# Attention kernel: cross attention's values in four runs per head, eight x-row buffers, an earlier accumulator copy

## The chip, the cores and the metric

One NeuronCore of a Trainium2 chip runs the whole program in one launch. The metric is device time in microseconds (us). The kernel before took 3008.78 us as the median of three runs (3000.91, 3008.78 and 3014.29).

## What is computed

Four sequences of 1024 rows and 512 features pass through a transformer block with causal self attention, cross attention over a context of 1024 rows, and an MLP; a last, plain attention over the same context is added. Sixteen heads of 32 features, float32 throughout. Cut to what matters here:

```python
def _mha(x, kv, Wq, Wk, Wv, mask, causal):
    Q = einsum('bsd,hdk->bhsk', x, Wq) * m;  K = einsum('bsd,hdk->bhsk', kv, Wk) * m
    V = einsum('bsd,hdk->bhsk', kv, Wv) * m
    energy = einsum('bhsk,bhtk->bhst', Q, K)        # keys beyond `lengths` get -inf
    score = softmax(energy / sqrt(dk), axis=-1)      # causal only in the first attention
    return einsum('bhst,bhtk->bhsk', score, V) * m
x1 = layernorm(x + _mha(x, x, W1..., mask0, causal=True))
x2 = layernorm(x1 + _mha(x1, context, W2..., mask1, causal=False))
x3 = layernorm(x2 + fc2(relu(fc1(x2))))
out = x3 + softmax(x3 @ context.T) @ context
```

## The kernel before

The program is a chain of six stages with a barrier between them: `project` (features of the self attention), `attend` with `causal=True` (its tiles are named self_...), `norm_project` (first layer norm and the features of cross attention, tiles proj_...), `attend` with `causal=False` (cross_...), `mlp`, and `attend_context` (last_...). The change touches `attend`, which is built twice, and `norm_project`.

**`attend`** handles 64 heads (4 sequences by 16) one after the other. In a head, with its 1024 queries and 1024 keys in eight tiles each of 128:

- TensorE makes the energies twice. `max_tiles` (matmuls of L567) writes an energy tile of 128 queries by 1024 keys to one of two wide PSUM buffers `mx`, and VectorE reduces it to the row maxima (`reduce_tiles`, L768; the buffer is free when `mx_read` counts). `turn_max` (L574) transposes the eight columns of maxima, VectorE splits them (`max_rows`, L774 and L776), and two DMAs put them as rows under the queries of the next head.
- `exp_block` (L584) writes the energies again, transposed (128 keys by 512 queries, maxima subtracted), to a ring of three PSUM banks `et`. ScalarE takes the exponentials into the weights in SBUF (`exps`, L698). A full head has 16 such blocks, two to a key tile; block m waits until the exponentials of block m-3 are done.
- `values` (L601, through `quarters`) multiplies a key tile's weights with the head's values into the one PSUM bank `acc`: four matmuls, each for 32 columns of the array and 256 queries, each stored as two instructions, so eight to a key tile. `sums` adds the softmax's denominators in the same way, with ones for the values. In the causal case GpSimd cuts the triangle and adds tiles in pairs; in the full case it adds tiles 1 to 7 in two chains (`add_link`, L737, five additions to a head), and the sums take tile 0 and the two chains.
- ScalarE copies `acc` to SBUF (`copy_acc`, L704), which frees `acc` for the next head (`acc_copied`), and SyncE's queue stores it.

TensorE's order is written out by hand. For the full case (`full_head`) it is four steps of (max tile of head n+1, two energy blocks of head n), then `values(n-1, 1)` (key tiles 4 to 7 and the sums over both chains), `turn_max(n+1)`, then four steps of (max tile of head n+2, two energy blocks of head n), then `values(n, 0)` (key tiles 0 to 3 and the sum over tile 0). `HALVES` is the number of `values` calls per head, `TILES` says which key tiles each takes, and `half_end[h]` is the number of exponentials behind which its tiles are complete: 8 and 16 in the full case, 5 and 9 of 9 in the causal one.

ScalarE's order is its own: the exponentials of head n in block order, with the copy of head n-1 put in ahead of block `half_end[0] + 2`, which is block 10 of 16 in the full case and block 7 of 9 in the causal one.

**`norm_project`** loads rows of x by tiles of 128 into R = 7 buffers `x{i}`, each with z (attention's result) in one of RZ = 4 buffers `z{i}`, normalises them in place and stores them. `load_tile` (L900) waits for the buffer's earlier tile to be stored, transposed and summed (only from tile R on), and for z's buffer with `wait(sp, y_done, n - RZ + 1)`. At the start SyncE's queue holds tiles 0 and 1, the gains, the first weights (`load_w(0)`), tiles 2 to R-1, the constants `sel` and `iota`, the second weights (`load_w(1)`), and then a loop over tiles that stores tile c, its mask, and loads tile c+R.

Of the kernel before, what the change touches and what calls it, by code (L numbers as in the profile page):

```python
# [49 lines left out]
def wait(eng, sem, value):  # L50

    if isinstance(value, int) and value <= 0:
        return
    eng.wait_ge(sem, value)
# [11 lines left out]
def f32(ap):  # L66
    return ap.bitcast(F32)
# [314 lines left out]
def attend(nc, stage, causal, ident, tri, scr, z_t, den):  # L382
# [2 lines left out]

    HEADS = GROUPS * HPG
    RING = 4
    HALVES = 2
    E_BANKS = 3
    READY = 3  # L390
    TURN = NC
    EARLY = ((0, 1), (2, 3), (7,)) if causal else ((0,), (1,), (2,), (3,))
    LATE = ((6,), (5,), (4,)) if causal else ((4,), (5,), (6,), (7,))
    TILES = ((0, 1, 7, 4), (2, 6, 3, 5)) if causal else ((0, 1, 2, 3), (4, 5, 6, 7))
    CHAINS = ((1, 3, 5, 7), (2, 4, 6))
    LINKS = NC - 1 - len(CHAINS)
    PAIRS = NC // 2
# [17 lines left out]
    BLOCKS = key_blocks()  # L415
    NE = len(BLOCKS)
    written = {i: max(k for k, (_, _, parts) in enumerate(BLOCKS) if any(p[0] == i for p in parts)) + 1 for i in range(NC)}
    half_end = [max(written[i] for i in TILES[h]) for h in range(HALVES)]
    CUTS = tuple(i for half in TILES for i in half)

# [5 lines left out]
    def from_tile(i):  # L426

        return lambda j: not causal or j >= i
# [5 lines left out]
    with ExitStack() as ctx:  # L434
# [65 lines left out]
        def weights(n, i, a, z):  # L500

            buffer, first = home(i)
            return pt[n % 2][buffer][:, a - first:z - first]
# [4 lines left out]
        def _(sp):  # L508
# [3 lines left out]
            def load(n):  # L512
# [6 lines left out]
                sp.dma_start(f32(kst[u][3 * DK:K_MAX, :]), len_mask[n, :].unsqueeze(0)).then_inc(qk_in[u], 16)  # L519
                wait(sp, av_done, HALVES * (n - 3))  # L520
                sp.dma_start(vst[u][:, :], v_heads[n, :, :]).then_inc(v_in[u], 16)
# [37 lines left out]
        def _(pe):  # L559
# [11 lines left out]
            def turn_max(n):  # L571

                pe.wait_ge(mx_read, number[n, TURN])
                pe.transpose(turned(n), shift[n % 2][:, :], ident[:, :]).then_inc(mx_done, 1)  # L574
# [14 lines left out]
            def quarters(at, lhs, rhs, present, start):  # L589


                last = None
                for r in range(HPG):
                    j = query_blocks(r)
                    halves = [a for a in range(2) if present(j[a])]
                    if not halves:
                        continue
                    lo, hi = halves[0], halves[-1]
                    blocks = rhs(j[lo] * P, (j[hi] + 1) * P).rearrange("p (j s) -> p j s", s=P)
                    dst = acc[r * DK:(r + 1) * DK, at + lo * P:at + (hi + 1) * P].rearrange("p (a s) -> p a s", s=P)  # L600
                    last = pe.matmul(dst, lhs, blocks[:, ::j[1] - j[0], :], start=start, stop=False,  # L601
                                     tile_position=(0, r * DK), skip_group_check=True)
                return last

            def sums(rhs, present):

                return quarters(2 * P, ones[:, :], rhs, present, False)

            def pair_sum(n, p):

                pe.wait_ge(sum_done, PAIRS * n + p + 1)
                sums(lambda a, z: weights(n, 2 * p, a, z), lambda j: j == 2 * p)
                return sums(lambda a, z: pair[n % 2][p][:, a:z], lambda j: j > 2 * p)

            def values(n, h):

                if h == 0:
                    pe.wait_ge(v_in[n % RING], 16 * (n // RING + 1))
                    wait(pe, acc_copied, n)
                pe.wait_ge(exp_done, NE * n + half_end[h])  # L620
                if causal:
                    pe.wait_ge(cut_done, NC * n + NC // HALVES * (h + 1))
                for i in TILES[h]:
                    last = quarters(0, vst[n % RING][:, i * DK:(i + 1) * DK], lambda a, z: weights(n, i, a, z),
                                    from_tile(i), i == 0)
                if causal:
                    for p in range(1, PAIRS) if h else range(1):
                        last = pair_sum(n, p)
                elif h == 0:
                    last = sums(lambda a, z: weights(n, 0, a, z), from_tile(0))  # L630
                else:
                    pe.wait_ge(sum_done, LINKS * (n + 1))
                    for c in range(2):
                        last = sums(lambda a, z: chain[n % 2][c][:, a:z], from_tile(0))
                last.then_inc(av_done, 1)
# [24 lines left out]
            def full_head(n):  # L660

                for x in range(4):
                    max_tiles(n + 1, LATE[x])
                    exp_block(n, 2 * x)
                    exp_block(n, 2 * x + 1)
                if n:
                    values(n - 1, 1)
                if n + 1 < HEADS:
                    turn_max(n + 1)
                for x in range(4):  # L670
                    max_tiles(n + 2, EARLY[x])
                    exp_block(n, 8 + 2 * x)
                    exp_block(n, 9 + 2 * x)
                values(n, 0)

            pe.wait_ge(ready, READY)
            for group in EARLY + LATE:
# [4 lines left out]
            for n in range(HEADS):  # L682
                if causal:
                    causal_head(n)
                else:
                    full_head(n)
            values(HEADS - 1, 1)

        @block.scalar
        def _(act):  # L690
            def exps(n, k):
                m = NE * n + k
                buffer, at, parts = BLOCKS[k]
                width = sum(z - a for _, a, z in parts)
                if k == 0:
                    wait(act, av_done, HALVES * (n - 1))
                act.wait_ge(et_done, m + 1)
                act.activation(pt[n % 2][buffer][:, at:at + width], et[m % E_BANKS][:, 0:width], ACT.Exp, scale=SCALE)\  # L698
                   .then_inc(exp_done, 1)

            def copy_acc(n):
                act.wait_ge(av_done, HALVES * (n + 1))
                wait(act, z_out[n % 2], 16 * (HPG + 1) * (n // 2))
                act.activation(acc_sb[n % 2][:, :], acc[:, :], ACT.Copy).then_inc(acc_copied, 1)  # L704

            act.wait_ge(ready, READY)
            for n in range(HEADS):
                for k in range(NE):
                    if k == half_end[0] + 2 and n:
                        copy_acc(n - 1)  # L710
                    exps(n, k)
            copy_acc(HEADS - 1)

        @block.gpsimd
        def _(pool):
# [26 lines left out]
            for n in range(HEADS):  # L742
                if causal:
                    for i in TILES[0]:
                        cut(n, i)
                    add_pair(n, 0)
                    for i in TILES[1]:
                        cut(n, i)
# [78 lines left out]
def norm_project(nc, stage, ident, x_rows, z_t, den, g_row, b_row, keep0, keep1, x1_rows, key_mask, kv_src,  # L827
# [3 lines left out]
    q_split, k_split, v_heads, len_mask = scr  # L831
    with ExitStack() as ctx:
        s = Space(nc, ctx, stage)
        R, RZ = 7, 4
        STEPS = 12
        BLOCKS = 2 * STEPS
        weights = (wq, wk, wv)
# [15 lines left out]
        x = [s.sb(f"x{i}", [P, D]) for i in range(R)]  # L853
# [1282 lines left out]
```

## Time and profile before

| what | value |
|---|---|
| median of three runs | 3008.78 us |
| the profiled execution | 3008.03 us |
| span of its instructions | 3006.3 us |
| busy: PE, PEld, VectorE, ScalarE, GpSimd | 91%, 66%, 61%, 43%, 51% |
| mean granted TensorE clock | 0.946 |
| self attention, about | 336 to 892 us |
| `norm_project`, about | 893 to 1340 us |
| cross attention, about | 1357 to 2250 us |

PE is the matmul side of TensorE and PEld its loading of weights. Matmuls are pipelined, so that one's recorded time overlaps the next one's: PE at 99% doesn't say that it never waits. What it does cost is read from the starts of successive groups.

### The profile page before, as it was taken

How to read it: one execution, taken by the hardware profiler on the slowest of the kernel's cores; microseconds unless marked ns; L12 is line 12 of the kernel's file. 1: busy time of each engine (PE TensorE's matmuls, PEld its weight loads, DVE VectorE, ACT ScalarE, POOL GpSimd, SP SyncE). 2: the span in 40 equal slices, each digit the busy share in tenths (PEclk: the TensorE clock that was granted, in tenths of full speed). 3: DMA queues.
4: the chain of work that ended last, by engine and by line, in shares of the span. 5: the costliest groups of instructions: out<-in, count | busy, mean ns of one | idle time of the engine just before them, and what ended most of it. 6: DMA issues, size and time to landing. Idle time of an engine off the chain costs nothing. (4 is left out here: it accounts for less than half of the span.)

```text
span 3006.3 us, 53378 instructions
## 1 busy us (share of the span) xinstructions
PE 2740.2 (91%) x20496; PEld 1987.2 (66%) x20496; DVE 1823.6 (61%) x3098; ACT 1279.8 (43%) x2497; POOL 1525.9 (51%) x1420
## 2 busy tenths in 40 slices
PE   7999799999982899969999999999985999699999
PEld 6888577777761677755555555555544777578777
DVE  6432577777745656427776666777647887443543
ACT  1212356565642334315666666666652333122222
POOL 0000488888875444307888888888883444000000
PEclk9999799999995899989999999999996999899999
DMA  6553444444437889733222232322314331412211
GB/s 250 215 197 141 129 126 122 128 127 126 122 92 161 200 203 230 203 109 82 74 79 79 73 86 73 83 75 77 81 37 137 99 98 39 154 43 98 98 35 36
DMA packets 215197, 346.98 MB, mean 115 GB/s; under 512 B 37760, under 2 KB 122368, under 8 KB 214944
## 3 DMA queue, kind: packets, MB, share of 16 engines
q1 hardware_dynamic: 214944, 343.56, 39.4%
q8 instruction: 164, 2.69, 0.4%
q14 instruction: 89, 0.73, 0.1%
HBM read 215.48 MB, written 126.89 MB: 114 GB/s over the span
## 5 line engine op out<-in xcount | busy, mean ns | idle before, releaser
L698 ACT ACTIVATE cross_weights<-cross_et 128x512 f32<-128x512 f32 x1024 | 532.2, 616 | 365.7 <-PE cross_et L584 362.8
L768 DVE TENSOR_REDUCE cross_shift<-cross_mx 128x1 f32<-128x1024 f32 x512 | 590.3, 1210 | 140.8 <-PE cross_mx L567 140.7
L737 POOL TENSOR_TENSOR cross_chain<-cross_chain,cross_weights 128x1024 f32<-128x1024 f32 x192 | 456.1, 2409 | 0.0
L764 DVE CUSTOM_DVE_ANT_0 self_mx<-self_mx,self_tri 128x128 f32<-128x128 f32 (+7 forms) x512 | 374.9, 777 | 69.6 <-PE self_mx L567 65.5
L698 ACT ACTIVATE self_weights<-self_et 128x512 f32<-128x512 f32 x576 | 304.3, 609 | 254.4 <-PE self_et L584 254.4
L737 POOL TENSOR_TENSOR cross_chain<-cross_weights 128x1024 f32<-128x1024 f32 x128 | 311.9, 2437 | 145.8 <-ACT cross_weights L698 145.8
L567 PE MATMUL cross_mx<-cross_k_stack,cross_q_stack 97*128 97x512 f32 x1024 | 360.6, 435 | 21.9 <-DMA cross_k_stack<-len_mask 20.1
L584 PE MATMUL cross_et<-cross_q_stack,cross_k_stack 99*128 99x512 f32 x1024 | 350.9, 414 | 5.8 <-ACT cross_weights L698 1.7
L727 POOL TENSOR_TENSOR self_pair<-self_weights 128x896 f32<-128x896 f32 (+3 forms) x256 | 328.8, 1309 | 0.0
L584 PEld LDWEIGHTS cross_et<-cross_q_stack,cross_k_stack 99*128 99x128 f32 x1024 | 193.0, 189 | 116.0 <-ACT cross_weights L698 77.8
L601 PE MATMUL cross_acc<-cross_weights,cross_v 128*32 128x256 f32 x4096 | 248.6, 383 | 0.0
L567 PEld LDWEIGHTS cross_mx<-cross_k_stack,cross_q_stack 97*128 97x128 f32 x1024 | 166.6, 192 | 117.9 <-DVE cross_shift L768 48.0
L567 PE MATMUL self_mx<-self_k_stack,self_q_stack 97*128 97x512 f32 (+3 forms) x768 | 227.1, 378 | 19.1 <-DMA self_k_stack<-len_mask 17.2
L584 PE MATMUL self_et<-self_q_stack,self_k_stack 99*128 99x512 f32 (+3 forms) x768 | 208.1, 363 | 0.7 <-ACT self_weights L698 0.7
L720 POOL TENSOR_SCALAR_AFFINE_SELECT self_weights<-self_weights 128x128 f32<-128x128 f32 x512 | 137.9, 293 | 112.1 <-ACT self_weights L698 112.0
L601 PEld LDWEIGHTS cross_acc<-cross_weights,cross_v 128*32 128x32 f32 x4096 | 120.4, 110 | 105.4 <-ACT cross_weights L698 22.2
L567 PEld LDWEIGHTS self_mx<-self_k_stack,self_q_stack 97*128 97x128 f32 x768 | 128.5, 194 | 70.4 <-DVE self_shift L764 19.3
L740 POOL MEMSET self_k_stack<- 32x1024 f32 x4 | 3.6, 946 | 314.7 <-POOLq L95 314.7
L601 PE MATMUL self_acc<-self_weights,self_v 128*32 128x128 f32 (+1 forms) x3328 | 152.1, 319 | 1.1 <-ACT self_acc_sb L704 1.1
L584 PEld LDWEIGHTS self_et<-self_q_stack,self_k_stack 99*128 99x128 f32 x768 | 131.4, 191 | 21.6 <-ACT self_weights L698 1.6
L601 PEld LDWEIGHTS self_acc<-self_weights,self_v 128*32 128x32 f32 x3328 | 106.3, 110 | 51.4 <-issue 25.3
L1627 POOL TENSOR_TENSOR mlp_rs<-mlp_rs,mlp_half 128x1 f32<-128x1 f32 x64 | 37.7, 589 | 182.1 <-DVE mlp_rs L1546 157.5
(240 smaller groups left out, 4848.3 us busy)
## 6 DMA issues: line engine op xcount, KB each, us to landing
self_k_stack<-k_split SPq DMA_DIRECT2D x192, 128.0 KB
self_q_stack<-q_split SPq DMA_DIRECT2D x192, 128.0 KB
cross_k_stack<-k_split SPq DMA_DIRECT2D x192, 128.0 KB
cross_q_stack<-q_split SPq DMA_DIRECT2D x192, 128.0 KB
proj_raw<-in_xt SPq DMA_DIRECT2D x16, 1024.0 KB, 8.4
v_heads<-proj_v_batch SPq DMA_DIRECT2D x8, 2048.0 KB, 8.7
q_split<-proj_stage0hi SPq DMA_DIRECT2D x16, 512.0 KB, 3.4
q_split<-proj_stage0lo SPq DMA_DIRECT2D x16, 512.0 KB, 4.3
```

The lines of the kernel that those rows point to most:

```text
L567: last = pe.matmul(scores(n, j, a, z), qst[n % RING][0:K_MAX, j * P:(j + 1) * P], kst[n % RING][0:K_MAX, a:z], start=True, stop=True)
L584: last = pe.matmul(et[m % E_BANKS][:, at:at + z - a], kst[n % RING][0:K_EXP, i * P:(i + 1) * P], qst[n % RING][0:K_EXP, a:z], start=True, ...
L601: last = pe.matmul(dst, lhs, blocks[:, ::j[1] - j[0], :], start=start, stop=False, tile_position=(0, r * DK), skip_group_check=True)
L698: act.activation(pt[n % 2][buffer][:, at:at + width], et[m % E_BANKS][:, 0:width], ACT.Exp, scale=SCALE)\
L720: pool.affine_select(out=part, in_=part, pattern=[[1, P]], compare_op=ALU.is_ge, fill=0.0, base=0, channel_multiplier=-1).then_inc(cut_don ...
L727: pool.tensor_tensor(pair[n % 2][p][:, a:], weights(n, 2 * p, a, S), weights(n, 2 * p + 1, a, S), ALU.add).then_inc(sum_done, 1)
L737: pool.tensor_tensor(chain[n % 2][c][:, :], so_far[:, :], pt[n % 2][i][:, :], ALU.add).then_inc(sum_done, 1)
L740: pool.memset(f32(kst[i][3 * DK:P, :]), 1.0).then_inc(k_ones, 1)
L764: dve.tensor_tensor_reduce(out=scores(n, j, 0, end), in0=scores(n, j, 0, end), in1=tri_sb[:, S - end:S], scale=-1.0, scalar=3e38, op0=ALU.add,
L768: dve.tensor_reduce(out, scores(n, j, 0, S), AX.X, ALU.max, negate=True).then_inc(mx_read, 1)
L1627: pool.tensor_tensor(rs[k][t][:, 1:2], rs[k][t][:, 0:1], half[:, :], ALU.pow).then_inc(rstd_done[k], 1)
```

## The change

In the full case the values of a head go out in four calls of two key tiles each. The first two stand behind the second and the fourth step of the head's second half, the other two behind the second and the fourth step of the next head's first half. The sum over tile 0 goes with the second call, those over the chains with the fourth. The copy of `acc` goes ahead of block `half_end[HALVES // 2 - 1]`: block 8 in the full case; in the causal case, whose runs stay two, block 5. In `norm_project` R becomes 8, so tile 7's loads stand ahead of the constants and `load_w(1)`.

```diff
@@ attend
-    HALVES = 2
+    HALVES = 2 if causal else 4
-    TILES = ((0, 1, 7, 4), (2, 6, 3, 5)) if causal else ((0, 1, 2, 3), (4, 5, 6, 7))
+    TILES = ((0, 1, 7, 4), (2, 6, 3, 5)) if causal else ((0, 1), (2, 3), (4, 5), (6, 7))
@@ values
-                elif h == 0:
+                elif h == 1:
                     last = sums(lambda a, z: weights(n, 0, a, z), from_tile(0))
-                else:
+                elif h == HALVES - 1:
                     pe.wait_ge(sum_done, LINKS * (n + 1))
@@ full_head
                     exp_block(n, 2 * x)
                     exp_block(n, 2 * x + 1)
-                if n:
-                    values(n - 1, 1)
+                    if n and x % 2:
+                        values(n - 1, 2 + x // 2)
                 if n + 1 < HEADS:
                     turn_max(n + 1)
                 for x in range(4):
                     max_tiles(n + 2, EARLY[x])
                     exp_block(n, 8 + 2 * x)
                     exp_block(n, 9 + 2 * x)
-                values(n, 0)
+                    if x % 2:
+                        values(n, x // 2)
@@ after the last head
-            values(HEADS - 1, 1)
+            for h in range(HALVES // 2, HALVES):
+                values(HEADS - 1, h)
@@ scalar engine
-                    if k == half_end[0] + 2 and n:
+                    if k == half_end[HALVES // 2 - 1] and n:
                         copy_acc(n - 1)
@@ norm_project
-        R, RZ = 7, 4
+        R, RZ = 8, 4
```

## Rows read from the trace of the kernel before

**Rows 1.** Windows, three stages: length, busy us of each engine, granted clock, DMA.
```profile
336.00:892.00 556.00, 551.68 (x6950) 419.36 (x6948) 403.52 (x1122) 326.57 (x638) 459.12 (x768) 0.99 0.43 120
893.00:1340.00 447.00, 338.87 (x1512) 267.71 (x1512) 217.06 (x402) 137.31 (x288) 172.73 (x196) 0.86 0.74 186
1357.00:2250.00 893.00, 884.14 (x7721) 519.21 (x7720) 609.04 (x628) 555.34 (x1088) 765.03 (x320) 0.99 0.28 75
```

**Rows 2.** Timeline, PE: start, us until its last end, group, count.
```profile
1508.27 1.93 PE L601 MATMUL cross_acc<-cross_weights,cross_v 128*32 128x256 f32 x32
1510.02 0.61 PE L601 MATMUL cross_acc<-cross_weights,cross_ones 128*32 128x256 f32 x8
1510.57 0.73 PE L567 MATMUL cross_mx<-cross_k_stack,cross_q_stack 97*128 97x512 f32 x2
1511.14 0.63 PE L584 MATMUL cross_et<-cross_q_stack,cross_k_stack 99*128 99x512 f32 x2
1511.61 0.63 PE L567 MATMUL cross_mx<-cross_k_stack,cross_q_stack 97*128 97x512 f32 x2
1512.08 0.71 PE L584 MATMUL cross_et<-cross_q_stack,cross_k_stack 99*128 99x512 f32 x2
1512.62 0.73 PE L567 MATMUL cross_mx<-cross_k_stack,cross_q_stack 97*128 97x512 f32 x2
...
1514.32 0.63 PE L584 MATMUL cross_et<-cross_q_stack,cross_k_stack 99*128 99x512 f32 x2
1514.88 1.93 PE L601 MATMUL cross_acc<-cross_weights,cross_v 128*32 128x256 f32 x32
...
1517.61 0.27 PE L574 MATMUL cross_mx<-all_ident,cross_shift 128*8 128x128 f32 x1
1517.64 0.71 PE L567 MATMUL cross_mx<-cross_k_stack,cross_q_stack 97*128 97x512 f32 x2
...
1522.14 1.93 PE L601 MATMUL cross_acc<-cross_weights,cross_v 128*32 128x256 f32 x32
```

**Rows 3.** Timeline, PE's weight loads, with idle time before them and its releaser.
```profile
1510.57 0.30 PEld L567 LDWEIGHTS cross_mx<-cross_k_stack,cross_q_stack 97*128 97x128 f32 x2 [0.41 <-issue]
...
1512.28 0.19 PEld L584 LDWEIGHTS cross_et<-cross_q_stack,cross_k_stack 99*128 99x128 f32 x1 [0.25 <-ACT cross_weights L698]
...
1513.75 0.30 PEld L567 LDWEIGHTS cross_mx<-cross_k_stack,cross_q_stack 97*128 97x128 f32 x2 [0.30 <-DVE cross_shift L768]
```

**Rows 4.** Timeline, VectorE: the four reductions of a half head.
```profile
1511.34 4.62 DVE L768 TENSOR_REDUCE cross_shift<-cross_mx 128x1 f32<-128x1024 f32 x4 [2.17 <-PE cross_mx L567]
```

**Rows 5.** Timeline, ScalarE, around a copy of the accumulator and the next one.
```profile
1518.62 1.09 ACT L698 ACTIVATE cross_weights<-cross_et 128x512 f32<-128x512 f32 x2 [2.78 <-PE cross_et L584]
1519.59 0.60 ACT L704 ACTIVATE cross_acc_sb<-cross_acc 128x512 f32<-128x512 f32 x1
...
1533.46 0.61 ACT L704 ACTIVATE cross_acc_sb<-cross_acc 128x512 f32<-128x512 f32 x1
```

**Rows 6.** Timeline, GpSimd: the last three chain additions of a head.
```profile
1508.32 7.13 POOL L737 TENSOR_TENSOR cross_chain<-cross_chain,cross_weights 128x1024 f32<-128x1024 f32 x3
```

**Rows 7.** The tile of self attention's copy: who waited for it, in all.
```profile
  PE self_acc L601: 1.1, 2
```

**Rows 8.** Timeline, start of the norm stage: SyncE's queue and VectorE.
```profile
916.34 0.42 SPq L898 DMA_DIRECT2D proj_raw<-in_wk  x1
...
921.20 0.75 DVE L1293 SCALAR_TENSOR_TENSOR proj_x<-proj_z,all_keep,proj_x 128x512 f32<-128x512 f32 x1
...
924.25 0.33 SPq L906 DMA_DIRECT2D proj_x<-in_x  x1
...
937.64 1.22 DVE L1257 CAST proj_w_hi<-proj_raw 128x2048 fp32r<-128x2048 f32 x1
```

**Rows 9.** The line of the weights' loads: time to landing of the three.
```profile
DMA to landing us min/median/max: 7.2/9.7/12.0
```

**Rows 10.** Timeline, same stage: the first sum of batch 1's x rows.
```profile
970.89 0.63 ACT L1125 ACTIVATE proj_abs<-proj_x 128x512 f32<-128x512 f32 x1 [19.36 <-DMA proj_x<-in_x]
```

## The prediction

> **What bounds the kernel now.** I read the stages' windows first, to see which engine fills each stage that the change touches and at what clock. TensorE is busy for 551.68 of 556 us in self attention and for 884.14 of 893 us in cross attention, at a granted clock of 0.99 in both [rows 1]. VectorE, ScalarE and GpSimd are busy for 68, 62 and 86% of cross attention. So TensorE sets the pace there, but its busy share hides waits, because recorded matmuls overlap. Therefore the timeline of its starts comes next: one head of cross attention, as a sum of what the array needs and of what is wait. In `norm_project` TensorE is busy for only 338.87 of 447 us, at a clock of 0.86, and there a transfer may set the pace.
>
> **The head's period.** Copies of two heads start at 1519.59 and 1533.46 us: 13.87 us per head [rows 5]. The terms, from the starts of groups [rows 2]:
> - A pair of full-width matmuls that follows another without wait takes 0.47 us (1511.14 to 1511.61, 1511.61 to 1512.08). A head has 8 pairs for maxima and 8 for energies: 7.52 us.
> - In a run of values four matmuls, one on each quarter of the array's columns, form a round. A head has 22 rounds: 16 of values (64 instructions), 2 of tile 0's sum and 4 of the chains'. The run of 10 rounds lasts from 1508.27 to 1510.57, 2.30 us; that of 12 from 1514.88 to 1517.61, 2.73 us. So a round costs 0.215 us, and 22 cost 4.73.
> - A switch between full-width work and a run costs something each time. Going in: the pair at 1514.32 takes 0.56 instead of 0.47 (0.09), and eight rounds from 1508.27 to 1510.02 take 1.75 instead of 1.72 (0.03). Coming out: the last two rounds, at 1510.02, last 0.55 instead of 0.43 until the next group (0.12), and the first pair, at 1510.57, takes 0.57 instead of 0.47 (0.10). Together 0.34 us for one run. The weight load after a run stood idle for 0.41 us with no one to wait for [rows 3]: it can't be pulled ahead under the tiled matmuls as it can under full-width ones. Two runs cost 0.68.
> - The transposition adds 0.03 (1517.61 to 1517.64).
>
> Sum 12.96 us. The other 0.91 us of the period are waits. They lie in the stretches of four steps: from 1510.57 to 1514.88 there are 4.31 us, where eight pairs with both ends of a switch take 8 x 0.47 + 0.19 = 3.95, so 0.36; from 1517.64 to 1522.14 there are 4.50, where the first pair's extra is 0.02 smaller (3.93), so 0.57. The weight loads name the waits. One for a maxima tile stood 0.30 us for VectorE, whose reductions come every 1.15 us (4.62 for four) while a step needs only 0.94 [rows 3, 4]; two buffers cover two tiles and not four. Others stood for ScalarE, through the ring of three banks, and in the second half the copy, 0.60 us long, sits in that queue [rows 3, 5].
>
> **Values in four runs.** Removed: nothing of the matmuls. Added: two more switches per head, 2 x 0.34 = 0.68 us, by the same rows (no row shows a run as short as four rounds; the shortest has ten, and both ends of a run are the same whatever its length, so I take 0.34 and keep 0.24 to 0.44). A rule that speaks against this change: the Trainium skill, page TensorEngine Tiling (Array Packing), section Key Properties, says that changing the tiling mode drains TensorE. The trace agrees, with the 0.41 us of idle weight loading; by that rule four drains instead of two would make the change a loss wherever no wait is removed.
>
> What it removes are the waits for VectorE. With four pairs and then four rounds a cycle is 0.57 + 0.47 + 0.47 + 0.56 = 2.07, plus 0.89 for the rounds with their entry, plus 0.12: 3.08 us. The first tile of maxima of a stretch can be read 0.77 us after its start (1510.57 to 1511.34 [rows 2, 4]), and two reductions are over 2.3 us later, at 3.1. The next stretch starts at 3.08; its first tile needs the first buffer, free since 2.0, and its second one, asked for at 4.0, needs the other, free since 3.1. Nothing waits for VectorE, with 0.9 us to spare. After the transposition VectorE has two short operations first, which the 0.9 us cover. The ring of three banks goes on to hold up the fourth energy block of each stretch: the pair at 1512.08 lasts 0.54 instead of 0.47, so 0.07, and its second load stood for ScalarE [rows 2, 3]. That is the stretch with block 0, whose exponential has one more wait ahead of it. Elsewhere I take 0.02. Left are 0.07 + 3 x 0.02 = 0.13 us.
>
> New period: 7.52 + 4.73 + 0.03 + 4 x 0.34 + 0.13 = 13.77. That is 0.91 - 0.13 = 0.78 of waits for 0.68 of switches: 0.10 us gained. These starts are rounded to 0.01 us; four switches of four terms each enlarge that to some 0.05. I take 0.13, between the sum and its upper end. Over 62 heads (the last two have no maxima left, GpSimd's chain ends them, and that doesn't change) it is **8 us**. Both ends: with a switch at 0.24 the gain is 0.33 per head, 20 us; at 0.44 it is a loss of 0.07, 4 us.
>
> The covers that this rests on. The chain sums stay at the same place of the next head, about 6.0 us after its start. The last addition ends at 1508.32 + 7.13 = 1515.45, and the sums begin 1.18 us later, at 1516.63 (eight rounds, 1.75, behind 1514.88) [rows 2, 6]. The shorter head takes some 0.2 of that, so it holds; GpSimd needs 7.13 for three additions, so 11.9 us for a head's five, and 13.7 are there. `values(n, 0)` now asks for `acc_copied` three groups sooner, which only the moved copy makes possible without a wait.
>
> **The copy ahead of block 8.** ScalarE stands idle for 2.78 us before block 8, waiting for its energies [rows 5]. The run of the chains ends at about 1517.7 (the transposition behind it starts at 1517.61 [rows 2]), the copy can start then, and ScalarE is free at most 0.60 us later, at 1518.3; block 8 starts at 1518.62 anyway. So the copy costs nothing in its new place. In the old one it delayed the ring; that is part of the 0.57 us already counted. Left in the old place, it would start 1.98 us after its stretch (1519.59 against 1517.61) and end 0.60 later, at 2.58, while `values(n, 0)` now wants `acc` at 2.07: a wait of 0.5 us per head.
>
> **The copy in self attention.** The same line moves it ahead of block 5, into the idle time behind `turn_max`. But there TensorE waited for the copy for 1.1 us in all [rows 7], and it is busy 99% [rows 1]. What ScalarE saves nobody waits for: 0, bounds 0 to 2 us gained.
>
> **Eight buffers of x rows.** Tile 7's load goes from 924.25 to behind tile 6, before the constants. Its z buffer is free once VectorE has made tile 3's residual, at 921.20 + 0.75 = 921.95. So SyncE's queue stands there, and what is behind it moves: the constants, and the second weights from 916.34 to about 923.4, 7 us later. These landed in 7.2 to 12.0 us [rows 8, 9], so by 930.6 to 935.4, and VectorE takes them at 937.64: hidden, with 2 us to spare. Tile 0's store moves too, and nothing needs it for tens of us. From tile 1's store on the queue is where it was. The stage's long stall is another: ScalarE stood for 19.36 us until 970.89, for x rows of the next batch in flight [rows 10]. Their load stands at the same place of the queue, behind all of batch 0's masks, and it isn't a buffer that it waits for. In the steady part the buffers are free long before. I take 0, with 2 us gained and 6 lost (weights late by a slow landing) as bounds.
>
> **Sum.** 3008.0 - 8 = 3000 us against the profiled execution, which lies 0.8 us under the median of the three runs.
>
> **The rivals.**
> - **The switch is cheaper than its rows**: the 0.09 before a run and the 0.10 after it could partly be waits for ScalarE and VectorE, as the loads there also stood. Then only 0.15 per switch is added, 0.30, and the gain is about 0.13 + 0.38 = 0.5 us per head, 31 us: 2977. For it: the load at a run's start is also put down to ScalarE. Against it: the values' weights were complete long before, and both runs show the same ends.
> - **Slower: the drains outweigh the waits.** If the ring or VectorE holds TensorE up after each short run as well, only half of the 0.91 goes, and the head is 0.68 - 0.45 = 0.23 us longer: 14 us, 3022. It decides from where less than 0.68 of the 0.91 us vanish. For it: the sum is a difference of two nearly equal terms. Against it: VectorE has 0.9 us to spare in every stretch. The drain rule named above speaks for it too.
> - **The weights of the norm stage come late.** The z wait holds up more than 2 us too much, TensorE starts later by up to 6 us, and the gain of cross attention is nearly given back: 3006.
> - **It does nothing**: with rounding against me the two terms cancel: 3008.
>
> **Chances.** Forecast (2994 to 3004) 0.50; cheaper switches or a gain above 14 us 0.24; late weights or cancelling terms (3004 to 3014) 0.17; slower 0.09. A measurement of this kernel tells about 0.5%, 15 us, from no change. Above that: faster 0.26 (the second case and a little of the first), slower 0.07, within it 0.67. The range reaches over half of the cheap-switch case and the cancelling one: 2979 to 3014.
>
> **What would show it.** A period between copies of 13.7 to 13.8 us; in the timeline of PE four runs per head, each with the 0.12 and 0.10 behind it; no weight load of a maxima tile that waits for VectorE; ScalarE's copy in the idle time before block 8, self attention's period unchanged, and VectorE's cast of the second weights still near 937. A run whose last pair takes 0.47 instead of 0.56 would prove the switch cheaper; weight loads that still wait for VectorE or ScalarE by more than 0.1 us in each stretch would prove the forecast wrong on the other side.

## The result, and the profile after

The changed kernel takes 3003.49 us (median of 20 runs, 2990.40 to 3007.06), the kernel before, on the same chip, 3013.43 us (20 runs, 3000.91 to 3020.06): 9.9 us less, a ratio of 0.9965 with an interval of 0.9955 to 0.9974. The profiled execution took 2990.40 us, with a span of 2988.7 and a mean granted clock of 0.948; that of before took 3008.03. So the two profiles stand 17.6 us apart, and the medians 9.9. The first question is which part of the 17.6 belongs to the change.

The windows of the three stages, columns as in [rows 1]:

```profile
336.00:892.00 556.00, 551.54 (x6950) 419.43 (x6948) 403.69 (x1122) 339.29 (x638) 460.13 (x768) 0.99 0.43 120
893.00:1332.00 439.00, 335.47 (x1512) 265.81 (x1512) 217.12 (x402) 137.77 (x288) 174.12 (x196) 0.87 0.75 189
1348.00:2240.00 892.00, 877.77 (x7722) 516.22 (x7721) 621.08 (x630) 567.18 (x1088) 763.59 (x320) 0.99 0.27 76
```

Self attention is as it was, TensorE busy for 551.54 of 556 us. The turns divide the rest. The transposition at L574 runs once per head; its row on the tile `cross_mx` gives the shortest, median and longest duration (ns) and the first and the last start (us). Before:

```profile
L574 PE MATMUL cross_mx<-all_ident,cross_shift x64: 272/273/377, 1352.9 to 2224.6; 128*8 128x128 f32 x64
```

After, with the same row of the tile `self_mx` ahead of it:

```profile
L574 PE MATMUL self_mx<-all_ident,self_shift x64: 272/273/376, 329.9 to 875.8; 128*8 128x128 f32 x64
...
L574 PE MATMUL cross_mx<-all_ident,cross_shift x64: 272/273/377, 1344.3 to 2206.7; 128*8 128x128 f32 x64
```

From the first to the last turn, 63 heads, cross attention took 871.7 us before and 862.4 after: 9.3 us. Between the last turn of self attention (875.7 before) and the first of cross attention, which is the norm stage, lie 477.2 us before and 468.5 after: 8.7 us, to which the experiments come back. What follows the last turn takes 781.7 and 782.0 us. So 9.3 us are cross attention's, close to the medians' 9.9, and the norm stage's 8.7, seen in one profile of each kernel, hardly show in the medians.

One head after, TensorE's timeline, the answer to [rows 2]:

```profile
1507.81 0.27 PE L574 MATMUL cross_mx<-all_ident,cross_shift 128*8 128x128 f32 x1
1507.84 0.71 PE L567 MATMUL cross_mx<-cross_k_stack,cross_q_stack 97*128 97x512 f32 x2
...
1509.33 0.64 PE L584 MATMUL cross_et<-cross_q_stack,cross_k_stack 99*128 99x512 f32 x2
1509.90 1.07 PE L601 MATMUL cross_acc<-cross_weights,cross_v 128*32 128x256 f32 x16
1510.90 0.72 PE L567 MATMUL cross_mx<-cross_k_stack,cross_q_stack 97*128 97x512 f32 x2
...
1512.98 1.07 PE L601 MATMUL cross_acc<-cross_weights,cross_v 128*32 128x256 f32 x16
1513.87 0.61 PE L601 MATMUL cross_acc<-cross_weights,cross_ones 128*32 128x256 f32 x8
1514.41 0.73 PE L567 MATMUL cross_mx<-cross_k_stack,cross_q_stack 97*128 97x512 f32 x2
...
1515.92 0.71 PE L584 MATMUL cross_et<-cross_q_stack,cross_k_stack 99*128 99x512 f32 x2
1516.56 1.07 PE L601 MATMUL cross_acc<-cross_weights,cross_v 128*32 128x256 f32 x16
1517.56 0.73 PE L567 MATMUL cross_mx<-cross_k_stack,cross_q_stack 97*128 97x512 f32 x2
...
1519.64 1.07 PE L601 MATMUL cross_acc<-cross_weights,cross_v 128*32 128x256 f32 x16
1520.53 1.05 PE L601 MATMUL cross_acc<-cross_chain,cross_ones 128*32 128x256 f32 x16
1521.51 0.27 PE L574 MATMUL cross_mx<-all_ident,cross_shift 128*8 128x128 f32 x1
```

From turn to turn 13.70 us. The four stretches of two steps last 2.06, 2.08, 2.15 and 2.08 us (1507.84 to 1509.90, 1510.90 to 1512.98, 1514.41 to 1516.56, 1517.56 to 1519.64). Without a wait four pairs and both ends take 4 x 0.47 + 0.19 = 2.07, or 2.05 behind the turn. So the stretch with block 0 waits for 0.08 us, the others for 0.01: some 0.11 in all. The runs of values last 1.00, 1.43, 1.00 and 1.87 us, and a run of four rounds by the prediction's terms 4 x 0.215 + 0.03 + 0.12 = 1.01. Both ends of a switch stand at a run of four rounds as they did at one of ten: the pair ahead of it lasts 0.57 (1509.33 to 1509.90), the pair behind it, the first L567 row after each run, 0.56 (1510.90 to 1511.46).

The weight loads around it, which answer to [rows 3]:

```profile
1509.90 0.59 PEld L601 LDWEIGHTS cross_acc<-cross_weights,cross_v 128*32 128x32 f32 x16 [0.24 <-issue]
1510.90 0.30 PEld L567 LDWEIGHTS cross_mx<-cross_k_stack,cross_q_stack 97*128 97x128 f32 x2 [0.41 <-issue]
...
1512.55 0.19 PEld L584 LDWEIGHTS cross_et<-cross_q_stack,cross_k_stack 99*128 99x128 f32 x1 [0.20 <-ACT cross_weights L700]
...
1514.41 0.19 PEld L567 LDWEIGHTS cross_mx<-cross_k_stack,cross_q_stack 97*128 97x128 f32 x1 [0.41 <-DVE cross_shift L770]
```

The last one is put down to VectorE, but it has the same 0.41 us as the one marked "issue", and it is the switch, as VectorE's timeline ([rows 4] before) shows:

```profile
1511.66 2.36 DVE L770 TENSOR_REDUCE cross_shift<-cross_mx 128x1 f32<-128x1024 f32 x2 [0.69 <-PE cross_mx L567]
```

The reductions now come in pairs. The load writes the first buffer of the two, whose reduction ended half way through this row, at about 1512.89, more than 1 us before the load's idle time began; the second ended at 1514.02, as it began. ScalarE, with the copy ([rows 5] before):

```profile
1507.94 0.60 ACT L706 ACTIVATE cross_acc_sb<-cross_acc 128x512 f32<-128x512 f32 x1 [1.01 <-PE cross_acc L601]
1508.82 2.07 ACT L700 ACTIVATE cross_weights<-cross_et 128x512 f32<-128x512 f32 x4 [0.27 <-PE cross_et L584]
```

The copy ends at 1508.54, and after it ScalarE still waits 0.27 us for block 8. GpSimd's last three additions ([rows 6] before) end at 1519.48, 1.05 us ahead of the sums at 1520.53, where 1.18 were to spare:

```profile
1512.39 7.09 POOL L739 TENSOR_TENSOR cross_chain<-cross_chain,cross_weights 128x1024 f32<-128x1024 f32 x3
```

On the tile `self_acc_sb` no one is listed as waiting for the copy (1.1 us before, [rows 7]). The norm stage's start, SyncE's queue and VectorE ([rows 8] before):

```profile
922.52 0.42 SPq L900 DMA_DIRECT2D proj_raw<-in_wk  x1
...
935.90 1.22 DVE L1259 CAST proj_w_hi<-proj_raw 128x2048 fp32r<-128x2048 f32 x1
```

The landing of the weights ([rows 9]) and ScalarE's stall ([rows 10]):

```profile
DMA to landing us min/median/max: 6.3/8.7/12.4
```

```profile
971.16 0.63 ACT L1127 ACTIVATE proj_abs<-proj_x 128x512 f32<-128x512 f32 x1 [21.39 <-DMA proj_x<-in_x]
```

The second weights are asked for at 922.52, 6.2 us later than before, and taken at 935.90 without a wait. The long stall is still there.

### The profile page after: what moved, and what is told of

It is laid out like the page before. It is cut to its first block and busy times, and to the rows that moved or that the text cites. A ratio compares the mean times of both kernels' runs of the same rounds, so it can differ in the third digit from the quotient of the medians.

```text
span 2988.7 us, 53380 instructions
## 1 busy us (share of the span) xinstructions
PE 2729.1 (91%) x20496; PEld 1981.8 (66%) x20496; DVE 1836.2 (61%) x3098; ACT 1304.9 (44%) x2497; POOL 1526.7 (51%) x1420
## 5 line engine op out<-in xcount | busy, mean ns | idle before, releaser
L770 DVE TENSOR_REDUCE cross_shift<-cross_mx 128x1 f32<-128x1024 f32 x512 | 602.0, 1216 | 170.4 <-PE cross_mx L567 170.4
L567 PE MATMUL cross_mx<-cross_k_stack,cross_q_stack 97*128 97x512 f32 x1024 | 354.9, 429 | 21.3 <-DMA cross_k_stack<-len_mask 19.5
L584 PE MATMUL cross_et<-cross_q_stack,cross_k_stack 99*128 99x512 f32 x1024 | 333.0, 406 | 1.6 <-ACT cross_weights L700 1.6
L601 PE MATMUL cross_acc<-cross_weights,cross_v 128*32 128x256 f32 x4096 | 273.9, 385 | 0.0
L567 PEld LDWEIGHTS cross_mx<-cross_k_stack,cross_q_stack 97*128 97x128 f32 x1024 | 171.6, 193 | 133.7 <-DVE cross_shift L770 58.5
L567 PE MATMUL self_mx<-self_k_stack,self_q_stack 97*128 97x512 f32 (+3 forms) x768 | 226.9, 378 | 19.7 <-DMA self_k_stack<-len_mask 17.7
L601 PEld LDWEIGHTS cross_acc<-cross_weights,cross_v 128*32 128x32 f32 x4096 | 107.0, 109 | 106.2 <-ACT cross_weights L700 44.2
L567 PEld LDWEIGHTS self_mx<-self_k_stack,self_q_stack 97*128 97x128 f32 x768 | 128.6, 194 | 70.7 <-DVE self_shift L766 19.4
```

The costliest lines, as they stand in the source:

```text
L567: last = pe.matmul(scores(n, j, a, z), qst[n % RING][0:K_MAX, j * P:(j + 1) * P], kst[n % RING][0:K_MAX, a:z], start=True, stop=True)
L584: last = pe.matmul(et[m % E_BANKS][:, at:at + z - a], kst[n % RING][0:K_EXP, i * P:(i + 1) * P], qst[n % RING][0:K_EXP, a:z], start=True, ...
L770: dve.tensor_reduce(out, scores(n, j, 0, S), AX.X, ALU.max, negate=True).then_inc(mx_read, 1)
```

## The experiments

Time says little here: runs of one kernel spread over 15 us, and the change is worth 10. The period of cross attention says more. In every table below it is the mean of 55 successive heads, from turn to turn, from the sixth head on. It was 13.863 us before and is 13.704 after. (Over all 63 the rows above give 13.84 and 13.69.) The prediction's account is that four runs buy back VectorE's waits and pay for two switches, and that the copy only makes room. But by the stretches of 4.50 us with the copy and 4.31 without it [rows 2] the copy alone might carry the whole gain, and so it was expected before that run. The other rivals were cheaper switches, and a gain that belongs to R.

**Each part by itself.** Eight buffers in the kernel before:

```diff
-        R, RZ = 7, 4
+        R, RZ = 8, 4
```

> The kernel before with eight buffers of x rows and nothing else. My theory: nothing in the norm stage waits for an x buffer but one load at its start, and the second weights move 7 us later under VectorE's cover: 0, within 2 us, a ratio of 1.000. Rival: the profiled run of the changed kernel has a norm stage some 8 us shorter, and if the eighth buffer does that, this kernel is 6 to 8 us faster, 0.9975 or less.

The four runs and the copy without them:

```diff
-        R, RZ = 8, 4
+        R, RZ = 7, 4
```

> The changed kernel with R back at 7: the four runs and the earlier copy. My theory: this carries the whole gain, period 13.70 us per head in cross attention against 13.86, 9 to 10 us, a ratio of 0.997. The rival of the eighth buffer expects about 0.999 here if the buffer carries most of it.

The kernel before, with nothing but the copy moved:

```diff
-                    if k == half_end[0] + 2 and n:
+                    if k == (half_end[0] if causal else 8) and n:
                         copy_acc(n - 1)
```

> The kernel before with only the copy of the accumulator moved: ahead of block 8 (cross) and block 5 (self). My theory as predicted: the waits of VectorE are most of the 0.91 us per head, the copy is only the 0.2 by which the second half waits more than the first, so a period of about 13.66 to 13.7. Worked out so, the copy alone would bring 10 to 12 us and the four runs nothing more, as their two more switches (0.68) take what they give back. Rival: the copy is only the enabling part, the four runs carry the gain, and this kernel stays at 13.8 or more, within 3 us of the one before.

The four runs with seven buffers, and the copy left where it was:

```diff
-                    if k == half_end[HALVES // 2 - 1] and n:
+                    if k == (7 if causal else 10) and n:
                         copy_acc(n - 1)
```

> Four runs, R = 7, with the copy in its old place (ahead of block 10). By my sum values(n, 0) then waits 0.5 us per head for the accumulator: a period of 14.2 us, 20 us slower than before (ratio 1.006 to 1.007). Rival: the ring's slack takes the copy and the period stays at 13.7 to 13.9.

| kernel | us, median (runs) | ratio to before, interval | period, us |
|---|---|---|---|
| before, on this chip | 3000.55 (17) | 1 | 13.863 |
| R = 8 alone | 2997.73 (12) | 0.9993, 0.9978 to 1.0007 | 13.852 |
| four runs and copy, R = 7 | 2989.28 (6) | 0.9958, 0.9943 to 0.9974 | 13.705 |
| copy alone | 2987.45 (6) | 0.9950, 0.9936 to 0.9965 | 13.677 |
| four runs, old copy, R = 7 | 3024.91 (6) | 1.0074, 1.0053 to 1.0095 | 14.32 |

(The period of before is that of its own profile.) This is the main finding. The copy alone gives 0.19 us per head, all of the gain and a little more. The four runs gain in neither order: beside the moved copy they cost 0.03, and without it 0.46 per head. The 0.03 is small; two profiles that differ in R alone lie up to 0.01 apart, and the times of the two kernels can't be told apart. The turns of the kernel with the copy alone:

```profile
L574 PE MATMUL cross_mx<-all_ident,cross_shift x64: 272/273/376, 1337.9 to 2198.7; 128*8 128x128 f32 x64
```

That is 860.8 us, less than the changed kernel's 862.4. Its timeline shows where the gain lies:

```profile
1501.15 0.71 PE L567 MATMUL cross_mx<-cross_k_stack,cross_q_stack 97*128 97x512 f32 x2
...
1505.48 1.93 PE L601 MATMUL cross_acc<-cross_weights,cross_v 128*32 128x256 f32 x32
...
1507.77 0.72 PE L567 MATMUL cross_mx<-cross_k_stack,cross_q_stack 97*128 97x512 f32 x2
...
1512.09 1.93 PE L601 MATMUL cross_acc<-cross_weights,cross_v 128*32 128x256 f32 x32
```

The stretch behind the turn takes 4.33 us where it took 4.50 [rows 2]; the other takes 4.32 and took 4.31. In the kernel before, a pair of energies behind the copy (which ran from 1519.59 [rows 5]) lasted 0.81 us (until 1521.07) instead of 0.47, and the load of its second matmul stood 0.51 us for ScalarE:

```profile
1520.26 0.97 PE L584 MATMUL cross_et<-cross_q_stack,cross_k_stack 99*128 99x512 f32 x2
```

```profile
1520.74 0.19 PEld L584 LDWEIGHTS cross_et<-cross_q_stack,cross_k_stack 99*128 99x128 f32 x1 [0.51 <-ACT cross_weights L698]
```

With the copy moved this pair lasts 0.56 us (from 1503.79 to 1504.35 in that kernel), but the one behind it 0.57 instead of 0.47, and its weight load waits for VectorE: the two maxima buffers hold up part of what the ring no longer does. Of the 0.34 us, 0.17 are left as gain. In the kernel with the old copy, TensorE and ScalarE show the wait that the prediction put at 0.5 us:

```profile
1511.37 0.64 PE L584 MATMUL cross_et<-cross_q_stack,cross_k_stack 99*128 99x512 f32 x2
1512.53 1.07 PE L601 MATMUL cross_acc<-cross_weights,cross_v 128*32 128x256 f32 x16 [0.52 <-issue]
```

```profile
1511.83 0.60 ACT L706 ACTIVATE cross_acc_sb<-cross_acc 128x512 f32<-128x512 f32 x1
```

The run starts just after the copy has ended (1512.43), 1.16 us behind the pair's start instead of 0.57: 0.59 us, and 14.32 - 13.705 = 0.61 by the periods (a period of 14.2 was expected).

**What the waits were.** If the prediction had the waits right, VectorE's are gone in the changed kernel, and make up most of the 0.91 us before. To take them away alone, the maxima's reductions read half of their elements, so half of the work of every maximum is left out. TensorE's work is unchanged. The edit, made in three kernels (line 768 before, 770 after):

```diff
-                        dve.tensor_reduce(out, scores(n, j, 0, S), AX.X, ALU.max, negate=True).then_inc(mx_read, 1)
+                        dve.tensor_reduce(out, scores(n, j, 0, S // 2), AX.X, ALU.max, negate=True).then_inc(mx_read, 1)
```

In the kernel before:

> The kernel before, with VectorE's reduction in cross attention over only the first 512 of 1024 energies (this leaves half of the maxima's work out). It takes VectorE's waits away. My theory, step by step from the starts: what is left of 0.95 us of waits is the ring's 0.08 in the first half and about 0.55 behind the copy in the second (the copy holds up the exponential of block 10, and block 13 waits for that): a period of 13.5 to 13.6 us against 13.86. Rival, VectorE makes nearly all of the waits (the prediction's reading): about 13.05.

In the kernel with the copy alone:

> The copy moved alone (two runs) and the same short reduction (half of the maxima's work left out). My theory: with both gone, the pure sum of pairs, rounds and two switches is left, 12.91 by the starts in ns, and 0.1 of ring: a period of 13.0 to 13.1. Rival: ScalarE's ring holds TensorE up by itself in stretches of four steps: 13.3 or more.

In the changed kernel with seven buffers:

> Four runs, moved copy, R = 7, and the short reduction (half of the maxima's work left out). My theory: with runs behind every second step VectorE is waited for no more, so nothing changes: 13.70 us. It would then be 0.65 us longer than two runs with the same reduction, the price of two more switches. Rival: VectorE still holds up some loads: 13.5 or less.

| period, us | old copy, two runs | early copy, two runs | early copy, four runs |
|---|---|---|---|
| full maxima | 13.863 | 13.677 | 13.705 |
| short maxima | 13.655 | 13.18 | 13.705 |
| VectorE's waits | 0.21 | 0.50 | 0 |

(One run each with short maxima: 2984.51, 2954.87 and 2983.59 us, before on this chip 3002.81.) Four runs do take VectorE away as a bound: in their kernel the maxima could cost half, and the period stays. But in the kernel before VectorE's waits were worth 0.21 us and not most of the 0.91. And the copy's, by the rows of the table, were worth 0.19 with VectorE's waits there and 0.475 without. Each of the two hides behind the other: whoever is taken away first gives some 0.2, both together 0.68. Nor did ScalarE get faster with the short maxima, which would be a rival cause: with the early copy and two runs an exponential took 599 ns on average with full maxima and 623 with short ones. The two kernels with two runs and short maxima came out 0.06 and 0.08 us above the ranges that I had expected (13.5 to 13.6 and 13.0 to 13.1): more of the ring's waits is left than I thought. For the same reason four runs are 0.525 us longer than two with short maxima, and not the 0.65 that I had put down. In the kernel with the copy alone and short maxima the period is 13.18, less the sum of the terms, 12.96: 0.22 us of ring waits are left (0.27 with unrounded starts, which give 12.91). Its two stretches of four steps say the same: 4.02 us behind the turn (from 1511.52 to 1515.54) and 4.10 in the next (from 1517.84 to 1521.94), where 3.93 and 3.95 need no wait, so 0.09 and 0.15. The first shows them as pairs of energies that last 0.51 and 0.60 instead of 0.47 and 0.56:

```profile
1513.96 0.67 PE L584 MATMUL cross_et<-cross_q_stack,cross_k_stack 99*128 99x512 f32 x2
1514.47 0.63 PE L567 MATMUL cross_mx<-cross_k_stack,cross_q_stack 97*128 97x512 f32 x2
1514.94 0.67 PE L584 MATMUL cross_et<-cross_q_stack,cross_k_stack 99*128 99x512 f32 x2
1515.54 1.93 PE L601 MATMUL cross_acc<-cross_weights,cross_v 128*32 128x256 f32 x32
```

With that the four runs add up. From 13.68, less 0.50 for VectorE, less 0.13 of the ring (by the stretches 0.24 falls to 0.11), plus 0.66 to 0.68 for two switches by their starts, it is 13.71 to 13.73, against 13.705 measured.

The groups of weight loads, 1400 to 2200 us, tell the same once one knows it, and mislead one who doesn't: they hold busy time, mean ns, and idle time by releaser. The kernel before, with and (second fence) without VectorE's waits:

```profile
L567 PEld LDWEIGHTS cross_mx<-cross_k_stack,cross_q_stack 97*128 97x128 f32 x924 | 147.2, 189 | 81.8 <-DVE cross_shift L768 37.2 <-issue 23.5 <-DVE cross_row_lo L776 10.9
L584 PEld LDWEIGHTS cross_et<-cross_q_stack,cross_k_stack 99*128 99x128 f32 x925 | 173.6, 188 | 100.8 <-ACT cross_weights L698 66.7
```

```profile
L584 PEld LDWEIGHTS cross_et<-cross_q_stack,cross_k_stack 99*128 99x128 f32 x939 | 175.9, 187 | 129.7 <-ACT cross_weights L698 105.0
```

What VectorE no longer takes, ScalarE takes: 66.7 becomes 105.0. The changed kernel, and then the same with short maxima:

```profile
L567 PEld LDWEIGHTS cross_mx<-cross_k_stack,cross_q_stack 97*128 97x128 f32 x934 | 153.3, 189 | 98.9 <-DVE cross_shift L770 48.2 <-issue 24.3 <-DVE cross_row_lo L778 10.8
```

```profile
L567 PEld LDWEIGHTS cross_mx<-cross_k_stack,cross_q_stack 97*128 97x128 f32 x932 | 153.1, 189 | 98.5 <-issue 72.0 <-DVE cross_row_lo L778 10.8
```

The 48.2 us put down to VectorE turn into "issue" (24.3 to 72.0), the sum stays at 98.5, and so does the period. They were the switch all along. (The two kernels also differ in R; with R = 7 and full maxima VectorE is given 48.6 us.)

**The switch.** Every key tile in a run of its own, eight runs, on the changed kernel with seven buffers (tile 0's sum goes with the fourth run, the chains' with the last):

```diff
-    HALVES = 2 if causal else 4
+    HALVES = 2 if causal else 8
...
-                    if x % 2:
-                        values(n, x // 2)
+                    values(n, x)
```

> Moved copy, R = 7, and a run of one key tile (two rounds, the sixth with four, the last with six) behind every step: eight runs per head. It measures the price of a switch by itself, at the shortest run. My theory: 12.91 + 6 more switches at 0.33 = 14.9 us, no wait for VectorE or ScalarE left, so a period of 14.85 to 15.0, 70 us slower than two runs. Rival, a short run's ends partly overlap full-width work: 14.3 or less.

One run: 3065.88 us, period 14.92. That is 1.21 us more than four runs for four more switches. If the last 0.13 us of waits went as well, a switch is 1.34 / 4 = 0.335; if none went, 0.30. So the 0.34 of the prediction holds within 0.04, and the rival's 0.15 is out. A run of two rounds in its timeline has both ends at full length, 0.56 for the pair ahead of it, 0.57 for run and pair behind it each:

```profile
1501.42 0.73 PE L567 MATMUL cross_mx<-cross_k_stack,cross_q_stack 97*128 97x512 f32 x2
1501.99 0.63 PE L584 MATMUL cross_et<-cross_q_stack,cross_k_stack 99*128 99x512 f32 x2
1502.55 0.64 PE L601 MATMUL cross_acc<-cross_weights,cross_v 128*32 128x256 f32 x8
1503.12 0.74 PE L567 MATMUL cross_mx<-cross_k_stack,cross_q_stack 97*128 97x512 f32 x2
```

**Is there a better version?** Two ways to take part of VectorE's 0.50 us without two more switches. First, the copy alone, with the first energy block of a stretch's last step ahead of its maxima, so that the fourth tile of maxima is asked for later; the same at both places:

```diff
+                    if x == 3:
+                        exp_block(n, 2 * x)
                     max_tiles(n + 1, LATE[x])
-                    exp_block(n, 2 * x)
+                    if x < 3:
+                        exp_block(n, 2 * x)
```

> Two runs, moved copy, full reductions, and the last maxima tile of each stretch one energy block later (between the two blocks of the fourth step). Theory: the fourth tile waits for its buffer until about 3.2 us after the stretch's start and is asked for at 3.0; one block later it needn't wait, and the ring takes back a part: 0.05 to 0.1 us per stretch, a period of 13.5 to 13.6 against 13.68, 5 to 11 us more than the copy alone (ratio to before 0.992 to 0.993). Rival: the block moved ahead waits for the ring as long as the tile waited for VectorE, and nothing changes (0.995).

Second, three runs, of three, three and two key tiles, with eight buffers and the copy ahead of block 8; `values(n, 0)` comes behind the third step of `EARLY`, the other two where odd steps of `LATE` end:

```diff
-    HALVES = 2 if causal else 4
+    HALVES = 2 if causal else 3
-    TILES = ((0, 1, 7, 4), (2, 6, 3, 5)) if causal else ((0, 1), (2, 3), (4, 5), (6, 7))
+    TILES = ((0, 1, 7, 4), (2, 6, 3, 5)) if causal else ((0, 1, 2), (3, 4, 5), (6, 7))
```

> Three runs per head, behind stretches of three, three and two steps (key tiles 0 to 2, 3 to 5, 6 and 7), moved copy. The pure sum is 12.91 + 0.33 = 13.24; a stretch of three waits once for VectorE, 0.17, and once for the ring, one of two for the ring alone: 13.6 to 13.7, the same as two or four runs. Rival, the third step is nearly free of waits: 13.4 to 13.5, 10 us better than either.

And three runs with the first edit, but at the step of each stretch of six pairs whose maxima are the third tile (`x == 1` with `LATE`, `x == 2` with `EARLY`):

```diff
+                    if x == 1:
+                        exp_block(n, 2 * x)
                     max_tiles(n + 1, LATE[x])
-                    exp_block(n, 2 * x)
+                    if x != 1:
+                        exp_block(n, 2 * x)
```

> Three runs as above, with the maxima tile of each third step one energy block later. If the tile's wait for its buffer is what a third step costs, 0.1 us goes in each of two stretches: 13.45 to 13.55, the shortest period of all. Rival: the energy block moved ahead waits for the ring of three banks as long (block 4 of a stretch needs the second exponential, done at about 2.1 us), and it stays at 13.6 to 13.7.

| kernel | us, median (runs) | ratio, interval | period, us |
|---|---|---|---|
| copy, last maxima later | 2984.82 (6) | 0.9953, 0.9936 to 0.9970 | 13.605 |
| three runs | 2985.87 (1) | one run alone | 13.64 |
| three runs, maxima later | 2997.57 (10) | 0.9982, 0.9965 to 0.9999 | 13.81 |

The first shortens the period by 0.07, the least that was expected (13.5 to 13.6); a ratio of 0.992 to 0.993 was expected with it and missed. The second's period is as expected, 0.04 under the copy alone. By their times neither can be told from the copy alone. The third missed: 13.45 to 13.55 was expected, and it is 0.17 longer than without the edit. Its timeline shows why:

```profile
1514.04 0.63 PE L567 MATMUL cross_mx<-cross_k_stack,cross_q_stack 97*128 97x512 f32 x2
1514.51 1.13 PE L584 MATMUL cross_et<-cross_q_stack,cross_k_stack 99*128 99x512 f32 x3
1515.48 0.63 PE L567 MATMUL cross_mx<-cross_k_stack,cross_q_stack 97*128 97x512 f32 x2
```

Three energy matmuls in a row last 0.97 us (1514.51 to 1515.48) where they need 3 x 0.235 = 0.71, and the load of the third stands for ScalarE:

```profile
1515.14 0.19 PEld L584 LDWEIGHTS cross_et<-cross_q_stack,cross_k_stack 99*128 99x128 f32 x1 [0.30 <-ACT cross_weights L708]
```

It wants a bank of the ring before ScalarE has freed it. The other stretch of six pairs has 0.98 (1519.63 to 1520.61). The maxima that were put off had been the time in which the ring recovered.

**The norm stage.** The 8.7 us between the two profiles were to come from somewhere. Here are its lengths in the profiles, one execution each, taken on several chips, from its first operation to the first of cross attention. With R = 7: before 443.9, then 432.6, 428.9, 431.0, 433.8, 433.5, 432.6, 432.5 and 435.9. With R = 8: after 436.1, then 439.3, 435.3 and 436.9. Edits to cross attention don't touch this stage, so with R = 7 its length varies by 15 us from profile to profile (7 without the one of before, the longest of all). Eight buffers didn't shorten it; the profiles, one each, lean the other way by some 3 us. The timed comparison of R alone allows at most 2 us of loss (its interval ends at 1.0007) and 7 us of gain. What in the stage varies I haven't settled.

## Why the prediction was right, and where it wasn't

- **The size** was right: 8 us were forecast, 9.9 came; a period of 13.77, or 13.74 with the gain of 0.13 that was taken, against 13.70. The absolute 3003.49 us lies in the range of 2994 to 3004 by half a us only, as the kernel before, too, took 4.7 us more in this comparison than the 3008.78 that the forecast started from.
- **The step that failed is "What it removes are the waits for VectorE"**, by which the gain was the four runs' and the copy a condition for them. The four runs do take VectorE's waits away, but these are worth 0.21 us alone in the kernel before and 0.50 once the copy is moved, the copy's 0.19 alone, both 0.68 together. The prediction had the copy in its account only as "part of the 0.57 us already counted" and gave it no number; the rows had shown a stretch of 4.50 us with the copy in it against 4.31 without, 0.2 us, and by that row alone the copy alone would have been forecast at 12 us. The right account of the change is: copy, 0.19 gained; four runs, 0.03 lost. That the size came out in spite of it is in part luck: both parts were in the change, so the sum needed only all waits before and all waits after, whoever caused them.
- **The sum of waits left, 0.13 us**, was right (13.70 less 13.57, the unrounded terms with four switches, and 0.11 by the stretches), and so was the 0.07 for the stretch with block 0 (0.08). The sign that was to prove it wrong, loads that wait for ScalarE by more than 0.1 us in each stretch, did show (0.20 us at 1512.55) and proves nothing: that stretch is 0.01 us longer than without waits, as most of a load's idle time lies under the matmuls before it. VectorE's 0.9 us to spare held: nothing changes with maxima half as long.
- **The switch at 0.34 us** was right at runs of 4 rounds (1.00 us) and nearly so at 2 (0.30 to 0.335), with the ends named: the pair ahead 0.57, the pair behind 0.56, the load idle for 0.41. The rule of the Trainium skill (TensorEngine Tiling (Array Packing), Key Properties), that a change of tiling mode drains TensorE, agrees with the 0.41 us that the load stands idle behind each run, and what it warned of came true: once the copy is moved, two more switches eat all that the four runs remove.
- **The copy's new place** was free, with 0.27 us to spare; left in the old one beside four runs it would have cost 0.5 us by the forecast and cost 0.61.
- **GpSimd's chain** kept its place, with 1.05 us to spare. **Self attention**: its turns span 545.9 us after (875.8 less 329.9) and 545.8 before; zero, as forecast.
- **Eight buffers**: the w_k load 6.2 us later, 922.52 for 923.4 forecast; the cast at 935.90, near the 937 forecast, and without a wait; the stall of ScalarE, 21.39 for 19.36, untouched. Zero within the interval.
- **The rivals.** The cheaper switch falls by the run of two rounds and by eight runs. "The drains outweigh the waits" is true of the four runs beside the copy, by 0.03 us and not 0.23. Without the moved copy the change would have been slower, at 1.0074, but by the wait for `acc` of some 0.6 us per head and not by the drains. Late weights didn't occur: the cast shows no wait.

## What to carry to other kernels

Price each part of a change by itself, also the one that is there "only to make room": here it was the whole gain. Where an engine waits for two partners in turn, the time that a profile puts down to one of them is no price for removing it; where both hold up the same engine, here the first to go gave 0.2 us and the second 0.5, and only an experiment that removes each and both tells the shares. A difference of two profiles can be twice that of the medians; compare stages, and ask whether the edit touches the stage that changed.

## What the runs showed of the hardware

The change between full-width matmuls and matmuls on quarters of the columns costs about the same whether the run between holds 2, 4 or 12 rounds: 0.30 to 0.34 us, with the weight load behind it idle for 0.41 each time. A short run hides none of its two ends. The load behind a run can be put down to an engine that had done its part before the idle time began: with short maxima three loads of each of 58 heads stand 0.41 us under "issue", 72 us in all; with full ones the profile gives two of the three, 48.2 us, to VectorE, and neither the idle time nor the period differs. And the norm stage, with the DMA engines busy for 0.74 of it, varied between 428.9 and 443.9 us from kernel to kernel with no edit that touches it, while the 63 turns of cross attention took 871.7 us and 871.5 with R as the only difference.
